# Scattering sums in a graph kernel: a quarter of the edges added up on TensorE in seven PSUM banks

### What is the reference?

```python
def _L1_gnn_ref(x, rows, cols, vals, weight):        # called with (h, src, dst, edge_weight, weight)
    gathered = x[cols] * vals[:, None]
    z = jax.ops.segment_sum(gathered, rows, num_segments=x.shape[0])
    return z @ weight
...
h = jnp.maximum(_layernorm(x, axis=-1), 0.0)
x = x + _L1_gnn_ref(h, src, dst, edge_weight, L1_gnn_weight)
```

### What was edited?

`stage_windows` goes; `stage_tiles` also makes the identity matrix, stores src as floats (`srcf_d`) and relative dst (`rel_d`). The clearing of the four tables moves into `stage_tensor_product`. `stage_scatter` is written anew: windows are 16 nodes for each tile, so that one matmul picks the rows of all eight tiles; src values come by a broadcast DMA. Six tiles of a group are scattered by indirect DMA as before. The other two ("banked") are added up in PSUM over all 100 x 125 nodes: `owner` (128 edges x node / 100) times `wide` (128 edges x 100 nodes x 32 channels, which is `hot`, 0/1 by node % 100, times the message). Tile 0's `wide` is one VectorE product; tile 1's is 32 ScalarE copies of `hot`, each with one column of the message as scale. `stage_scattered_product` adds the four tables to these sums.

The core of the new `stage_scatter`:

```diff
+    BANKED = 2
+    SENT = J - BANKED
+    ALL = NB * C
+    BANKS = -(-ALL // 512)
...
         @block.gpsimd
...
+                        for j in range(SENT):
+                            turn, k = divmod(b * SENT + j, TABLES)
+                            pool.wait_ge(scattered[k], trip * (16 * SENT * U // TABLES) + 16 * turn + 16)
...
         @block.scalar
         def _(act):
+            act.sem_inc(kept, 1)
+            act.sem_inc(widened2, 1)
...
                         m = act.snap((p * TRIPS + it) * U + b + 1)
-                        act.wait_ge(totalled, m)
+                        act.wait_ge(totalled, m + 1)
                         act.wait_ge(flushed, m)
-                        act.activation(acc[b % 2][:, :, :].rearrange("p j c -> p (j c)"),
-                                       totals[b % 2][:, 0:J * C], ACT.Copy).then_inc(kept, 1)
+                        act.activation(acc[b][:, :, :].rearrange("p t c -> p (t c)"), totals, ACT.Copy).then_inc(kept, 1)
+                        for i in range(1, BANKED):
+                            act.wait_ge(picked, (m + 1) * (2 * BANKED))
+                            act.wait_ge(summed, m)
+                            for c in range(C):
+                                ins = act.activation(wide[b % 2][i][:, :, c], hot[b % 2][i][:, :], ACT.Copy,
+                                                     scale=msg[b % 2][:, SENT + i, c:c + 1])
+                            ins.then_inc(widened2, 1)
...
         @block.vector
...
+                        dve.tensor_scalar(placeT[s][:, :], rel[b][:, :], node[:, 0:1], None, ALU.is_equal).then_inc(placed, 1)
+                        dve.wait_ge(summed, m)
+                        dve.wait_ge(widened, m)
+                        for i in range(BANKED):
+                            dve.tensor_scalar(owner[s][i][:, :], iota_c[:, 0:P], part[:, tile, i], None, ALU.is_equal)\
+                               .then_inc(picked, 1)
+                            dve.tensor_scalar(hot[s][i][:, :], iota_c[:, 0:NB], key[:, tile, i], None, ALU.is_equal)\
+                               .then_inc(picked, 1)
+                        compare(group + 1, (b + 1) % U, uses(trip, b, 1), s, dve.snap(m + 1))
+                        dve.wait_ge(drawn, m + U)
+                        dve.tensor_tensor(msg[s][:, :, :], drawn_ps.rearrange("p (j c) -> p j c", c=C),
+                                          bc(nrm_all[:, bass.ds(group * J, J)], [P, J, C], 2), ALU.mult).then_inc(weighed, 1)
+                        dve.wait_ge(weighed, m)
+                        dve.wait_ge(picked, (m + 1) * (2 * BANKED))
+                        dve.tensor_tensor(wide[s][0][:, :, :], bc(hot[s][0][:, :], [P, NB, C], 2),
+                                          bc(msg[s][:, SENT, :], [P, NB, C], 1), ALU.mult).then_inc(widened, 1)
...
         @block.tensor
         def _(pe):
+            def banked(s, start=False, stop=False):
+
+                for i in range(BANKED):
+                    for n in range(BANKS):
+                        width = min(512, ALL - 512 * n)
+                        ins = pe.matmul(bank[n][:, 0:width], owner[s][i][:, :],
+                                        wide[s][i][:, :, :].rearrange("p b c -> p (b c)")[:, 512 * n:512 * n + width],
+                                        start=start, stop=stop and i == BANKED - 1)
+                    if start:
+                        break
+                ins.then_inc(summed, 1)
+
+            pe.sem_inc(drawn, U)
+            pe.sem_inc(totalled, 1)
...
+                        pe.wait_ge(kept, m)
+                        pe.matmul(drawn_ps, placeT[s][:, :], win[b][:, :, :].rearrange("p t c -> p (t c)"),
+                                  start=True, stop=True).then_inc(drawn, 1)
+                        pe.wait_ge(picked, m * (2 * BANKED))
+                        pe.wait_ge(widened, m)
+                        if BANKED > 1:
+                            pe.wait_ge(widened2, m)
+                        banked((b + 1) % 2)
+                        pe.wait_ge(compared, m + U)
+                        pe.wait_ge(weighed, m)
+                        for j in range(SENT):
+                            ins = pe.matmul(totals[:, C * j:C * j + C], same[(b + 1) % 2][:, j, :],
+                                            msg[s][:, j, :], start=True, stop=True)
                         ins.then_inc(totalled, 1)
```

More of the change, by code:

```diff
@@ L95, in bc @@
     return ap.unsqueeze(axis).broadcast_to(shape)
[L98 to L156, removed]
@@ L1160, in spots @@
                 ins.then_inc(spotted, 1)
+            act.wait_ge(w_zeroed, 2)
+            full = (NODES + SPARE) // P
+            cleared = 0
+            for k in range(TABLES):
+                rows = sums_d[k][0:full * P, :].rearrange("(p b) c -> p (b c)", p=P)
+                for first in range(0, full * C, 784):
+                    act.dma_start(rows[:, first:first + 784], zero[:, 0:784]).then_inc(sums_cleared, 16)
+                    cleared += 16
             act.wait_ge(w_loaded, 16)
@@ L1507, in _, with stage_scatter @@
                 dve.tensor_tensor(xs, xs, bank[n % 2][0:NP, 0:C * count], ALU.add).then_inc(added, 1)
-def stage_scatter(nc, ctx, table, src, dstrel_d, edge_weight, sums_d, iota_c, ident, base_d, passes_d):
+def stage_scatter(nc, ctx, table, srcf_d, rel_d, sums_d, z, iota_c, idx_all, nrm_all, base_all, passes_all):
     m_ = Maker(nc, ctx)
[L1519 to L1523, removed]
-    msg = [m_.sb(f"sc_msg{b}", [P, J, C]) for b in range(2)]
[L1525 to L1532, removed]
+    BANKED = 2
+    SENT = J - BANKED
+    ROUND = 1.5 * 2 ** 23
+    SENTS = SENT * C
+    ALL = NB * C
+    BANKS = -(-ALL // 512)
+    line = [m_.sb(f"sc_line{b}", [P, SENT, P]) for b in range(U)]
+    rel = [m_.sb(f"sc_rel{b}", [P, P]) for b in range(U)]
+    win = [m_.sb(f"sc_win{b}", [P, J, C]) for b in range(U)]
+    placeT = [m_.sb(f"sc_placeT{b}", [P, P]) for b in range(2)]
+    srcf = [m_.sb(f"sc_srcf{b}", [P, SENT]) for b in range(2)]
+    same = [m_.sb(f"sc_same{b}", [P, SENT, P]) for b in range(2)]
+    before = m_.sb("sc_before", [P, SENT, P])
+    later = m_.sb("sc_later", [P, SENT])
+    move = m_.sb("sc_move", [P, SENT])
+    row = [m_.sb(f"sc_row{b}", [P, SENT], I32) for b in range(U)]
+    msg = [m_.sb(f"sc_msg{b}", [P, J, C]) for b in range(2)]
+    acc = [m_.sb(f"sc_acc{b}", [P, SENT, C]) for b in range(U)]
+    part = m_.sb("sc_part", [P, NG, BANKED])
+    key = m_.sb("sc_key", [P, NG, BANKED])
+    hot = [[m_.sb(f"sc_hot{b}_{i}", [P, NB]) for i in range(BANKED)] for b in range(2)]
+    owner = [[m_.sb(f"sc_owner{b}_{i}", [P, P]) for i in range(BANKED)] for b in range(2)]
+    wide = [[m_.sb(f"sc_wide{b}_{i}", [P, NB, C]) for i in range(BANKED)] for b in range(2)]
@@ L1533, in stage_scatter @@
     lower = m_.sb("sc_lower", [P, P])
     spare = m_.sb("sc_spare", [P, 1])
[L1535 to L1542, removed]
@@ L1550, in stage_scatter @@
-    views = [group_rows(src, 1), group_rows(dstrel_d, 1), group_rows(edge_weight, 1)]
-    LOADS = len(views) + 1
-    STEPS = 4
-    full = (NODES + SPARE) // P
-    TURNS_P = NG + 1
-    def uses(p, it, b):
-        return p * (TRIPS + (1 if b == 0 else 0)) + it + 1
+    zero = m_.sb("sc_zero", [P, C])
+    full = (NODES + SPARE) // P
+    node = m_.sb("sc_node", [P, 1])
+    sixteen = m_.sb("sc_sixteen", [P, 1])
+    base_sb = m_.sb("sc_base_sb", [1, T], I32)
+    bank = [m_.ps(f"sc_bank{i}", [P, 512]) for i in range(BANKS)]
@@ new lines, in stage_scatter @@
+    shared = m_.ps("sc_shared", [P, 512])
+    drawn_ps, totals = shared[:, 0:J * C], shared[:, J * C:J * C + SENTS]
+    line_loaded = [m_.sem(f"sc_line_loaded{b}") for b in range(U)]
+    rel_loaded = [m_.sem(f"sc_rel_loaded{b}") for b in range(U)]
+    win_loaded = [m_.sem(f"sc_win_loaded{b}") for b in range(U)]
+    scattered = [m_.sem(f"sc_scattered{k}") for k in range(TABLES)]
+    (shaped, setup, blank, started, based, placed, drawn, floated, compared, steps, rows_ready, weighed, picked, widened, widened2,
+     totalled, kept, flushed, moved, asked, summed) = (m_.sem("sc_" + n) for n in (
+        "shaped", "setup", "blank", "started", "based", "placed", "drawn", "floated", "compared", "steps", "rows_ready", "weighed",
+        "picked", "widened", "widened2", "totalled", "kept", "flushed", "moved", "asked", "summed"))
@@ L1562, in _, with load_line @@
         def _(sp):
-            load_windows(sp, base_sb, passes_sb, base_d, passes_d, base_loaded)
-            sp.wait_ge(zeroed, 1)
-            for k in range(TABLES):
-                sp.dma_start(sums_d[k][0:full * P, :].rearrange("(p b) c -> p (b c)", p=P), zero[:, 0:full * C])\
-                  .then_inc(cleared, 16)
-            def load(b, g, index):
-                start = sp.value_load(base_sb[0:1, bass.ds(index, 1)], min_val=0, max_val=DUMP)
-                for buf, view in zip((ids[b], rel[b], val[b]), views):
```

(195 more changed lines are left out.)

136 lines of the change are left out of this document (59 added, 77 removed).

### Where does the old version spend its time?

The page is one execution under the profiler, slowest core; times in us unless marked ns, Lnnn a source line. Parts: engine busy times, 40 slices in busy tenths (PEclk is TensorE's granted clock), DMA queues, the critical chain, the costliest instruction groups (busy, mean ns, idle before and its releaser), DMA issues. The chain is left out here.

```text
span 14101.6 us, 308796 instructions
## 1 busy us (share of the span) xinstructions
PE 10471.2 (74%) x84193; PEld 7207.9 (51%) x84193; DVE 6938.9 (49%) x21031; ACT 8119.4 (58%) x30514; POOL 10091.6 (72%) x9413
## 2 busy tenths in 40 slices
PE   1888888777778777689996666666666666666666
PEld 0444444477777777678884333333333333333333
DVE  4888888743343433355553333334333334333333
ACT  3444444300000000077776888886888886988887
POOL 1666666488888888677774777775777775777775
PEclk6999999866666667689998999998999998999998
DMA  3333333222222222200001111111111111111111
GB/s 92 69 69 69 69 70 69 66 11 11 11 11 11 11 11 11 27 16 12 12 12 20 21 21 21 21 21 21 21 21 21 21 21 21 21 21 21 21 21 21
DMA packets 1053795, 400.66 MB, mean 28 GB/s; under 512 B 784264, under 2 KB 1021010, under 8 KB 1051216
## 3 DMA queue, kind: packets, MB, share of 16 engines
q0 software_dynamic: 486272, 154.13, 11.8%
q1 hardware_dynamic: 508798, 122.34, 4.4%
q10 hardware_dynamic: 58656, 123.36, 3.3%
HBM read 320.58 MB, written 78.54 MB: 28 GB/s over the span
## 5 line engine op out<-in xcount | busy, mean ns | idle before, releaser
L785 POOL DMA_INDIRECT got_s<-table,idx_s x4992 | 4777.2, 957 | 1604.6 <-issue 1476.2
L829 ACT ACTIVATE xk_s<-got_s,bas_s 128x32 f32<-128x32 f32 x19968 | 4421.1, 309 | 374.0 <-DMA got_s<-table,idx_s 360.4
L941 PE MATMUL cross_s<-spot_s,xk_s 128*128 128x256 f32 x9984 | 3452.4, 438 | 1541.4 <-ACT xk_s L829 1291.9
L941 PEld LDWEIGHTS cross_s<-spot_s,xk_s 128*128 128x128 f32 x9984 | 1627.9, 201 | 3287.2 <-issue 1724.7
L1624 POOL DMA_INDIRECT sums_d<-sc_acc,sc_row x1664 | 2626.9, 1579 | 543.0 <-issue 542.4
L844 DVE TENSOR_TENSOR agg<-agg,out_s 128x16 f32 x5040 | 820.4, 163 | 3779.3 <-PE out_s L899 3773.2
L1087 POOL DMA_INDIRECT p_got<-table,p_idx x1672 | 1610.6, 963 | 776.4 <-issue 475.7
L878 DVE TENSOR_TENSOR spot_s<-bas_s,place_s 128x256 f32<-128x256 f32 x4992 | 2079.9, 417 | 8.3 <-issue 0.4
L1640 ACT ACTIVATE sc_acc<-sc_totals 128x256 f32<-128x256 f32 x208 | 79.9, 384 | 3078.4 <-PE sc_totals L1727 3078.4
L797 ACT ACTIVATE kept_s<-cross_s 128x512 f32<-128x512 f32 x2496 | 1456.1, 583 | 276.3 <-PE cross_s L941 275.4
L1223 DVE TENSOR_TENSOR p_prod<-p_ys,p_hid 128x1024 f32<-128x1024 f32 x1248 | 1469.4, 1219 | 56.3 <-PE p_ys L1381 6.5
(11 more groups left out here) (288 smaller groups left out, 13661.4 us busy)
## 6 DMA issues: line engine op xcount, KB each, us to landing
p_hid<-hid_d ACTq DMA_DIRECT2D x209, 512.0 KB
got_s<-table,idx_s POOLq DMA_INDIRECT x4992
bas_s<-basis_d SPq DMA_DIRECT2D x624, 80.0 KB
p_win<-table SPq DMA_DIRECT2D x1680, 2.0 KB
p_got<-table,p_idx POOLq DMA_INDIRECT x1672
sums_d<-sc_acc,sc_row POOLq DMA_INDIRECT x1664
basis_d<-ba_basis SPq DMA_DIRECT2D x13, 1280.0 KB
n_got<-table,n_idx POOLq DMA_INDIRECT x1040
```

Of the source, the lines that this page charges most:

```text
L785: pool.indirect_dma_start(out=got[b][:, j, :], out_offset=None, in_=table[:, :], in_offset=bass.IndirectOffsetOnAxis(ap=idx[b][:, j:j + 1] ...
L829: ins = act.activation(xk[s][:, j, k, :], got[b][:, j, :], ACT.Copy, scale=bas[b][:, j, k:k + 1])
L941: ins = pe.matmul(cross[j // 2][:, :, j % 2, :], xk[s][:, j, :, :].rearrange("p k c -> p (k c)"), spot[s][:, j, :, :].rearrange("p k n -> ...
```

### How long did it take before?

| what | value |
|---|---|
| time, median of 3 | 14101.92 us (14096.99 to 14105.12) |
| the profiled execution: its own time | 14103.39 us |
| its span in the profile | 14101.6 us |
| busy over the whole span | PE 74%, weight loads 51%, DVE 49%, ACT 58%, POOL 72% |
| in the 1,000 us from 4000 us on, inside `stage_scatter`: busy | PE 791.67, DVE 398.53, ACT 25.74, POOL 838.26 us |
| granted TensorE clock there, as a share of full speed | 0.68 |

### Faster or slower?

Slower: a run takes 12.8% more time than it did.

The changed kernel takes 15912.01 us (median of 4, 15910.13 to 15915.26) against 14101.26 us before (median of 4 too; the table of the time before has three of them): a ratio of 1.1283, 95% interval 1.1268 to 1.1298. It is 1811 us slower. The profiled execution took 15915.26 us, its span is 15913.5 us.

What follows compares the result with a forecast made beforehand. The prediction took GpSimd's indirect DMA issues to bound the scatter stage before; after, ring terms summing to 25.1 us a group, 9.9 over before, gave +2050 us, about +2030 net: 16130 us, range 15550 to 16950.

Steps and rivals of the forecast that it cites:

- What bound the kernel before: Scatter stage before the change: GpSimd's eight indirect DMA issues set the pace, 15.24 us a group.
- The ring: Scatter stage: semaphores make eviction, ScalarE's copies, TensorE's banked matmuls and the next totals add up without overlap, 25.1 us a group.
- The sizes: Scatter stage: the summed terms give 25.1 us a group, 9.9 over before, +2050 us over 208 groups.
- Copies: ScalarE's 32 copies of 100 elements in each group: about 0.27 us each, 8.5 us in all.
- Banked matmuls: TensorE's 6,400 fp32 columns a group: 11.5 us at the high clock, 13.9 with the clock's loss.
- Totals: TensorE's totals in each group, six of eight kept: 1.6 us.
- Eviction and semaphores: Each group's eviction of the totals by ScalarE, 0.38 us, and semaphores, 0.7 us.
- The clock: TensorE's banked matmuls: a gap of some 9 us each round should let the clock fall, adding 2.4 us.
- The other side: Copies beside the previous group's banked matmuls: about 13.5 us a group, 13740 us; waits forbid it; faster given chance 0.05.
- Outside the groups: The stage that goes gives back a few tens of microseconds, turning +2050 us into about +2030.

### Why was the prediction right?

The forecast was 16130 us, range 15550 to 16950, slower; measured were 15912.01. The main cause is the order of ScalarE's program. It evicts a group's totals before it makes that group's 32 copies, TensorE's banked matmuls wait for the copies, and the next totals stand behind those matmuls. So copies (8.78 us), banked matmuls (13.27 us) and totals (1.42 us) follow one another in a ring of 23.89 us a group (a round), where the kernel before took 15.06. With nothing changed but that order, the copies set before the eviction, the kernel took 13686.95 us: 2225 us less, and 3.0% less than before the change.

- **What bound the kernel before.** The prediction said GpSimd's eight issues a group. Right: 8 times (1.579 + 0.30) is 15.03 us, and the round measured 15.06. The prediction took 15.24, since the 543.0 us of idle time that it added in held some 36 us ahead of the first issue (543.0 less 1663 times 0.305).
- **The ring.** The prediction read off the semaphores that eviction, copies, banked matmuls and totals add up. Right. When half of the copies were left out, the time fell by 885 us, 4.26 us a group for 4.30 us of copies: they stood on the path at nearly full length. With one tile banked and no copies the kernel took 14063.71 us: the whole loss was gone, though half of the passes too. With the second tile's product on VectorE and all 28 passes kept it took 14080.41 us, so TensorE's passes alone were not the loss.
- **The sizes.** Predicted 25.1 us a round, measured 23.89. Copies: 8.5 against 8.78. Banked matmuls: 13.9 against 13.27. Totals: 1.6 against 1.42. Eviction and semaphores: 1.08 against 0.41, since the first copy starts before the eviction's 0.33 us are over. The banked term was long at the high clock already: 11.5 us were forecast, and without a gap the passes took 10.91. Two terms had no row behind them, 0.27 us a copy and 0.7 us of semaphores; a copy measured 0.274 us, and the semaphores are inside the 0.41. The round was forecast 1.2 us too long, 250 us of time; the round of before, forecast 0.18 too long, took 37 of that back. That leaves 213 of the 218 us by which the forecast was too high.
- **The clock.** The prediction charged 2.4 us a round for the low level. Its rows gave the cost of a pass at either level, but not how many passes would run at the low one, so that this size came out is in part luck. Shown: the same 28 passes took 13.43 us after an idle gap of 8.07 us and 10.91 us without it, 2.5 us apart; the granted clock was 0.79 and 1.00. The Trainium skill, "TensorE: Matmul & The Clock Gate", section "HAM oscillation — how this bites in real kernels", says that a wait between bursts of matmuls can make every burst start at the low clock. By that rule each round would pay again, and the trace agrees: in all 83 rounds between 3000 and 5000 us the first six steps from pass to pass take 0.66 to 0.99 us, and the rest 0.43 or less.
- **The other side.** The prediction named copies that run beside the banked matmuls of the group before, with 13.5 us a group and 13740 us, and said that the waits as written don't allow it (its 13.9 + 1.6 less 2.4 is 13.1; 13.5 has the eviction in it). With the order turned it was 13.12 us and 13687.
- **Outside the groups.** Predicted were 20 us gained; 26 remain when the rounds are taken off. The scatter stage starts at 2736 instead of 2748 us, which is 12 of them; where the rest was gained is open.

The idle time that the copies cost (8.07 us) and the clock lost behind it (2.5 us) are 10.6 of the 10.77 us a group between the changed kernel and the one with the copies first.

### What carries over to other kernels?

Where engines hand one group on to each other, write down for each engine the order of its own program beside the waits, and follow one buffer round: a job that needs only the messages, put behind a job that needs the totals, inherits that wait and closes a ring. The sign here was that no engine was busy for even two thirds of the stretch (TensorE 646, ScalarE 375, GpSimd 487 of 1,000 us) while two waited for each other; the terms then add up, and here TensorE's clock fell after each gap as well. Moving one job within an engine's own program was worth more here (2225 us) than moving it to another engine (1832 us).

### What did the runs show of the hardware that was not expected?

A GpSimd issue of an indirect DMA that starts while VectorE's wide product runs ends 1.42 to 1.44 us after the product's end, so nearly all of its length comes behind it. An undisturbed issue takes 1.55 us. With the copies set before the eviction, the issue at 4014.74 took 3.21 us and ended 1.43 us after the product (4013.03 + 3.49); so did all 153 that started inside a product between 3000 and 5000 us. An issue that was under way when the product began was not held up: the one at 4012.89, 0.14 us before the product, took 1.55 us, and the other 152 no more than 1.57. With both products on VectorE, which follow each other, an issue that began beside the first took 4.72 us; the next took 3.10 and ended 1.44 us after the second. Of 271 issues there that started inside a product, 265 were held up, and the other six had begun within 0.05 us of the product's start. Shorter products do the same: in the changed kernel the issue at 5022.53 took 2.22 us and ended 1.43 us after `sc_before` (5022.37 + 0.95), whose two inputs lie in SBUF too, while issues that started beside `sc_msg`, which reads one of its inputs from PSUM, kept their 1.55 us.

The Trainium skill, "SBUF — State Buffer", section "Who interferes with whom", says that a VectorE instruction with two SBUF inputs contends with a GpSimd instruction that reads SBUF; the trace agrees. The same section reports a probe in which a `tensor_tensor` did not stall a DMA, with a reason that it calls inferred; here a `tensor_tensor` held up the issue of an indirect DMA, 3.21 us against 1.55, and the measurement decides.

This also tells what sets the pace of the version with the copies before the eviction, 13.12 us a group. GpSimd looks full there (six issues of 1.885 us on average and six gaps of 0.305 are 13.14), but that sum shows nothing: an issue that comes earlier into a product is only stretched longer, and the one at 4014.74 came 1.71 us into it. No engine is seen waiting for GpSimd there. TensorE's own chain fills the round: 0.53 us from the picked rows to the banked matmuls, 10.75 to the totals, 1.46 to the eviction and 0.38 back. So TensorE sets that pace, as far as these waits show it; no run shortened TensorE's work or GpSimd's alone.

With both products on VectorE a group took 15.07 us on average. There two issues are held up, VectorE waits 2.8 us a group for GpSimd to free `sc_row`, and TensorE behind it for VectorE. That this is why it is slower than ScalarE's copies in the right order is read from these waits and not shown by a run of its own.

A gap of 3.77 us on TensorE cost as much clock on average as one of 8.07: the 28 passes behind it took 13.45 and 13.43 us. The long gap gave six long steps from pass to pass in every round; with the short one their number changed from round to round, between four and seven.
